# A new order of the front on TensorE: a round of eight large blocks, the maxima turned in another bank, the context split in halves

### Which function is being tuned?

```python
def _L0_xattn_ref(x, context, ...):          # x is layer-normed; 256 context rows, all of them "image" rows
    q = rms_norm(x @ w_q.T + b_q, g_q)       # 16 heads of 32
    k_img = rms_norm(ctx_img @ w_k_img.T + b_k_img, g_k_img)
    v_img = ctx_img @ w_v_img.T + b_v_img
    img_x = attention(q, k_img, v_img)       # softmax over 256 keys, per head
    return img_x @ w_o.T + b_o

def _L0_ffn_ref(hidden_states, ...):         # 2048 rows, 8 experts, the best 2 of each row
    logits = h @ router_weight.T + router_bias
    top_vals, top_idx = jax.lax.top_k(logits, 2)
    top_w = jax.nn.softmax(top_vals, axis=-1)
    ...                                      # gate, up, sigmoid, down for the chosen experts
    return jnp.einsum('te,eth->th', scores, expert_out)

x = x + _L0_xattn_ref(_layernorm(x), ctx, ...)
x = x + _L0_ffn_ref(_layernorm(x), ...)
```

### What does the change do?

- `AT`: another order for all steps, with a period of 200. On TensorE a round (200 numbers) now is: k0, m0, scores, x0, prob0, o0, x1, peak1, val0, o1, m1, r0, prob1, hk0, q0, bias0, peak2, k1, val1, m2, r1, prob2, hq0, q1, bias1, peak3, val2, v0, m3, hk1, router, prob3, hq1, v1, val3, rank, peak0. The groups of heads in it are those of the batch before the one that is projected; o, r, router and rank belong to the batch before that (two back), scores and bias to the one three back.
- A batch's steps now lie between 7 (x0; k0 has 2) and 737 (bias1).
- `BANK`: the maxima `m0` to `m3` turn in bank 5, not in 6. Bank 5 now also holds q0, q1, v1, o0, router and scores; bank 4 has k0, k1, v0, o1 and rank; bias0 and bias1 go to 6.
- The context is split in two halves of 128 rows (`A.ctx0`, `A.ctx1`, `G.ctx0`, `G.ctx1`), so that half `t` may be overwritten once `v0` or `v1` of the batch before is done, and k0 needs the first half alone.
- ScalarE's scaling waits for the selector only once (u = 2).
- `S.blank` for batches 0 and 1 stands before the load of batch 2; `S.resid` is later.

The diff, cut to its core:

```diff
-PERIOD = 100
+PERIOD = 200
 AT = {
-    "x0": -25, "x1": -19, "k0": -14, "q0": -11, "k1": 4, "q1": 5, "v0": 30, "v1": 35, "hk0": -2, "hq0": 9, "hk1": 24,
-    "hq1": 28, "peak0": 32, "peak1": 54, "peak2": 75, "peak3": 87, "m0": 37, "m1": 71, "m2": 82, "m3": 89, "prob0": 50,
...
+    "x0": 7, "x1": 43, "k0": 2, "q0": 74, "k1": 93, "q1": 137, "v0": 146, "v1": 184, "hk0": 73, "hq0": 134, "hk1": 161,
+    "hq1": 182, "peak0": 191, "peak1": 243, "peak2": 289, "peak3": 341, "m0": 205, "m1": 263, "m2": 302, "m3": 353,
+    "prob0": 226, "prob1": 265, "prob2": 327, "prob3": 373, "val0": 247, "val1": 297, "val2": 344, "val3": 385,
+    "o0": 426, "o1": 454, "r0": 464, "r1": 514, "router": 561, "rank": 585, "scores": 606, "bias0": 678, "bias1": 737,
+    "V.stats": -100, "V.hn0": -58, "V.hn1": 15, "V.xl0": 28, "V.xl1": 52, "V.nq0": 85, "V.nq1": 144, "V.lk0": 58,
+    "V.lq0": 117, "V.lk1": 159, "V.lq1": 193, "V.max0": 210, "V.max1": 247, "V.max2": 270, "V.max3": 326, "V.div0": 252,
+    "V.div1": 312, "V.div2": 356, "V.div3": 412, "V.res0": 444, "V.res1": 463, "V.row0": 447, "V.row1": 495,
+    "V.choose": 571, "V.place": 608, "V.weigh": 591, "V.base0": 684, "V.base1": 721, "A.xh0": 21, "A.xh1": 32,
+    "A.sq_k0": 12, "A.sq_q0": 89, "A.sq_k1": 117, "A.sq_q1": 154, "A.nk0": 24, "A.nk1": 137, "A.hk0": 62, "A.hq0": 130,
+    "A.hk1": 165, "A.hq1": 189, "A.v0": 182, "A.v1": 194, "A.m0": 212, "A.m1": 248, "A.m2": 301, "A.m3": 359,
+    "A.exp0": 222, "A.exp1": 281, "A.exp2": 333, "A.exp3": 388, "A.oh0": 267, "A.oh1": 332, "A.oh2": 368, "A.oh3": 414,
+    "A.r0": 457, "A.r1": 513, "A.gap": 568, "A.scores": 616, "G.xroot": -56, "G.root_k0": 48, "G.root_q0": 84,
+    "G.root_k1": 134, "G.root_q1": 136, "G.ol0": 270, "G.ol1": 336, "G.ol2": 352, "G.ol3": 451, "G.root2_0": 455,
+    "G.root2_1": 479, "G.slots": 582, "S.load": -149, "S.resid": 409, "S.out0": 671, "S.out1": 691, "S.blank": -117,
+    "A.ctx0": -44, "G.ctx0": -55, "A.ctx1": 4, "G.ctx1": -19,
 }
 ONCE = {
...
+    "V.gates": 437, "V.more": 201, "V.w3": 171, "fold": 179, "A.e0": 1750, "V.e0": 1754, "A.e1": 1761, "V.e1": 1764,
+    "A.e2": 1780, "V.e2": 1779, "S.e": 1649,
 }
 BANK = {...
-        "m0": 6, "val0": 7, "m1": 6, "val1": 7, "m2": 6, "val2": 7, "m3": 6, "val3": 7, "fold": 7,
-        "o0": 4, "r0": 6, "o1": 5, "r1": 6, "router": 4, "rank": 5, "scores": 4, "bias0": 5, "bias1": 4}
+        "m0": 5, "val0": 7, "m1": 5, "val1": 7, "m2": 5, "val2": 7, "m3": 5, "val3": 7, "fold": 7,
+        "o0": 5, "r0": 6, "o1": 4, "r1": 6, "router": 5, "rank": 4, "scores": 5, "bias0": 6, "bias1": 6}
...
-            def context_high(b):
+            def context_high(b, t):
                 P.wait_ge(S_("d_c"), 16 * (b + 1))
-                P.wait_ge(S_("proj"), 6 * b)
-                e.activation(cth[:], cr[:], ACT.Copy).then_inc(S_("ctx_hi"), 1)
+                P.wait_ge(S_("proj"), 6 * (b - 1) + 5 + t)
+                e.activation(half_of(cth, t), half_of(cr, t), ACT.Copy).then_inc(S_("ctx_hi"), 1)
```

More of the change, by code:

```diff
@@ L124 @@
                                    + [(step(i, "act"), 1, 0, ("s", i, 0)) for i in range(NT) if KIND[i] == "S"])]
-PERIOD = 100
+PERIOD = 200
 AT = {
[11 rows of a table removed]
-    "A.r1": 152, "A.gap": 166, "A.scores": 182, "G.ctx": -14, "G.xroot": -37, "G.root_k0": -13, "G.root_q0": -11,
-    "G.root_k1": 5, "G.root_q1": 35, "G.ol0": 84, "G.ol1": 106, "G.ol2": 107, "G.ol3": 133, "G.root2_0": 148,
-    "G.root2_1": 160, "G.slots": 166, "S.load": -67, "S.resid": 37, "S.out0": 178, "S.out1": 214, "S.blank": 64,
[13 rows of a table added]
+    "G.root2_1": 479, "G.slots": 582, "S.load": -149, "S.resid": 409, "S.out0": 671, "S.out1": 691, "S.blank": -117,
+    "A.ctx0": -44, "G.ctx0": -55, "A.ctx1": 4, "G.ctx1": -19,
 }
 ONCE = {
-    "A.w0": -74, "A.w1": -6, "A.w2": 4, "A.w3": 27, "V.w0": -41, "V.rows": -3, "V.first": 2, "V.w1": -1, "V.w2": 18,
-    "V.gates": 102, "V.more": 58, "V.w3": 48, "fold": 13, "A.e0": 796, "V.e0": 795, "A.e1": 806, "V.e1": 810,
-    "A.e2": 813, "V.e2": 825, "S.e": 766,
+    "A.w0": -25, "A.w1": 33, "A.w2": 107, "A.w3": 181, "V.w0": -18, "V.rows": 8, "V.first": 73, "V.w1": 55, "V.w2": 123,
+    "V.gates": 437, "V.more": 201, "V.w3": 171, "fold": 179, "A.e0": 1750, "V.e0": 1754, "A.e1": 1761, "V.e1": 1764,
+    "A.e2": 1780, "V.e2": 1779, "S.e": 1649,
 }
@@ L415, in xs_loads, with half_of @@
             return 16 * sum(len(rows(j)) for j in range(i % 3, i + 1, 3))
+        def half_of(tile, t):
+            return tile[:].rearrange("p (c n) -> p c n", c=C)[:, :, t * 128:(t + 1) * 128]
         def over_weights(P):
@@ L471, in project @@
                     ll = [ctl[:, c * S + t * 128:c * S + (t + 1) * 128] for c in range(C)]
-                    P.wait_ge(S_("ctx_lo"), b + 1)
+                    P.wait_ge(S_("ctx_lo"), 2 * b + t + 1)
                 w = W[name[0]]
@@ L510, in turn_max @@
                 bank_free(P, f"m{g}", b)
-                turn(bank[6], mx[:].rearrange("p t n -> p (t n)"), 2).then_inc(S_("m_turned"), 1)
+                turn(bank[5], mx[:].rearrange("p t n -> p (t n)"), 2).then_inc(S_("m_turned"), 1)
             def probs(b, g):
@@ L1204, in normalise @@
                 P.wait_ge(S_("root"), u + 1)
-                P.wait_ge(S_("sel_set"), 1)
+                if u == 2:
+                    P.wait_ge(S_("sel_set"), 1)
                 P.wait_ge(S_("h_turned"), u - 2)
@@ L1223, in max_copy @@
                 P.wait_ge(S_("logit"), 4 * b + g - 1)
-                e.activation(nm[g % 2][:], bank[6][:, 0:256], ACT.Copy).then_inc(emptied(f"m{g}", b)[0], 1)
+                e.activation(nm[g % 2][:], bank[5][:, 0:256], ACT.Copy).then_inc(emptied(f"m{g}", b)[0], 1)
             def probs(b, g):
@@ L1260, in scalar @@
                         weight_high(w)
-                for b in at(s, "A.ctx"):
-                    context_high(b)
+                for t in range(2):
+                    for b in at(s, f"A.ctx{t}"):
+                        context_high(b, t)
                 for t in range(2):
@@ L1378, in root, with context_low @@
                 e.tensor_tensor(dst, tmp, exponent, ALU.pow).then_inc(sem, 1)
[L1380 to L1383, removed]
+            def context_low(b, t):
+                P.wait_ge(S_("ctx_hi"), 2 * b + t + 1)
+                P.wait_ge(S_("proj"), 6 * (b - 1) + 5 + t)
+                e.tensor_tensor(half_of(ctl, t), half_of(cr, t), half_of(cth, t).bitcast(F32), ALU.subtract).then_inc(S_("ctx_lo"), 1)
             for s in range(FIRST, LAST):
-                for b in at(s, "G.ctx"):
-                    context_low(b)
+                for t in range(2):
+                    for b in at(s, f"G.ctx{t}"):
+                        context_low(b, t)
                 for b in at(s, "G.xroot"):
@@ L1473, in load_context @@
             def load_context(b):
-                P.wait_ge(S_("ctx_lo"), b)
+                P.wait_ge(S_("ctx_lo"), 2 * b)
                 e.dma_start(cr[:], ctxT[b]).then_inc(S_("d_c"), 16)
```

### What does the profiler show before the change?

The page is one execution under the profiler, slowest core; times in us unless marked ns, Lnnn a source line. Parts: engine busy times, 40 slices in busy tenths (PEclk is TensorE's granted clock), DMA queues, the critical chain, the costliest instruction groups (busy, mean ns, idle before and its releaser), DMA issues.

```text
span 922.3 us, 16319 instructions
## 1 busy us (share of the span) xinstructions
PE 813.1 (88%) x6494; PEld 634.0 (69%) x6494; DVE 638.0 (69%) x1274; ACT 431.8 (47%) x646; POOL 365.2 (40%) x337
## 2 busy tenths in 40 slices
PE   4889799897997989979866389999999999999995
PEld 3556667566675666756634288888888797979783
DVE  5655655646556566564574598988978788888892
ACT  4433343333333334333350166576666666666752
POOL 2112132321323203232121534747575775667432
PEclk9989999899998999989986599999999999999998
DMA  8094036161261612714410676878787876978753
GB/s 309 27 300 163 2 110 215 59 214 53 98 227 59 202 65 84 242 59 169 189 70 0 224 256 190 252 250 246 229 277 209 261 233 207 294 204 265 216 163 68
DMA packets 48461, 160.51 MB, mean 174 GB/s; under 512 B 5123, under 2 KB 5507, under 8 KB 38786
## 3 DMA queue, kind: packets, MB, share of 16 engines
q0 software_dynamic: 21232, 99.79, 34.5%
q1 hardware_dynamic: 27154, 59.69, 18.9%
HBM read 104.19 MB, written 57.10 MB: 175 GB/s over the span
## 4 chain that ended last, share of the span: by engine, by line
PE 48%; DMA 13%; DVE 11%; POOL 10%; issue 8%; ACT 8%; POOLq 0%; SPq 0%; DVEq 0%; ACTq 0%
DMA raw<-in_wga,wx 9%; PE bank L543 7%; POOL out L1450 6%; PE bank L453 6%; PE bank L479 5%; PE bank L480 5%; PE bank L481 5%; DVE el L1028 4%; PE quad L504 4%; ACT pt L1232 3%; PE quad L524 3%; POOL xs L1430 2%; PE bank L446 2%; PE bank L448 2%; PE bank L447 2%
## 5 line engine op out<-in xcount | busy, mean ns | idle before, releaser
L1255 ACT ACTIVATE eh<-raw 128x2048 fp32r<-128x2048 f32 x72 | 137.2, 1911 | 83.6 <-DMA raw<-in_wga,wx 67.2
L1028 DVE TENSOR_TENSOR el<-raw,eh 128x2048 fp32r<-128x2048 f32 x72 | 164.6, 2287 | 14.0 <-ACT eh L1255 13.3
L685 PE MATMUL quad<-xh,eh 128*128 128x256 f32 x480 | 138.7, 289 | 2.2 <-DVE el L1028 2.2
L687 PE MATMUL quad<-xh,el 128*128 128x256 f32 x480 | 136.2, 284 | 0.0
L686 PE MATMUL quad<-xl,eh 128*128 128x256 f32 x480 | 135.5, 282 | 0.0
L855 DVE TENSOR_REDUCE mx<-quad 128x8 f32<-128x2048 f32 x32 | 73.3, 2291 | 55.3 <-PE quad L504 55.3
L1450 POOL DMA_INDIRECT out<-ys,ti x39 | 88.3, 2264 | 57.4 <-ACT ys L1343 38.6
L685 PEld LDWEIGHTS quad<-xh,eh 128*128 128x128 f32 x480 | 91.0, 190 | 2.4 <-issue 2.4
L686 PEld LDWEIGHTS quad<-xl,eh 128*128 128x128 f32 x480 | 91.8, 191 | 0.0
L687 PEld LDWEIGHTS quad<-xh,el 128*128 128x128 f32 x480 | 90.7, 189 | 0.0
L1232 ACT ACTIVATE pt<-quad 128x2048 f32<-128x2048 f32 x32 | 60.1, 1879 | 36.8 <-PE quad L528 36.8
(11 more groups left out here) (231 smaller groups left out, 1968.0 us busy)
## 6 DMA issues: line engine op xcount, KB each, us to landing
hs<-wh SPq DMA_DIRECT2D x16, 2084.0 KB, 15.4
xt<-in_x SPq DMA_DIRECT2D x8, 512.0 KB, 5.5
cr<-in_ctxT SPq DMA_DIRECT2D x8, 512.0 KB, 4.1
xb<-in_x SPq DMA_DIRECT2D x8, 512.0 KB, 6.1
out<-xb SPq DMA_DIRECT2D x16, 256.0 KB, 2.0
pt<-in_w SPq DMA_DIRECT2D x3, 1024.0 KB, 6.1
raw<-in_wgb SPq DMA_DIRECT2D x1, 1028.0 KB, 8.3
pt<-in_w SPq DMA_DIRECT2D x4, 256.0 KB, 6.0
```

The source lines that it names most:

```text
L685: e.matmul(o, lh, xh[p][:, c, :], start=c == 0, stop=False)
L687: done = e.matmul(o, ll, xh[p][:, c, :], start=False, stop=c == C - 1)
L1028: e.tensor_tensor(wl[p][:, part, :], raw[part][:, 0:GW], wh[p][:, part, :].bitcast(F32), ALU.subtract).then_inc(S_(f"e_lo{part}"), 1)
L1255: e.activation(wh[p][:, part, :], raw[part][:, 0:GW], ACT.Copy).then_inc(S_(f"e_hi{part}"), 1)
```

### How fast was the old version?

| what | value |
|---|---|
| median of 3 runs | 923.29 us (920.74 to 924.88) |
| the profiled execution's own time | 924.09 us |
| its span, first to last instruction | 922.3 us |
| busy: PE, DVE, ACT, POOL | 813.1, 638.0, 431.8, 365.2 us |
| mean granted TensorE clock | 0.942 of full speed |
| chain that ended last, by engine | PE 48%, DMA 13%, DVE 11%, POOL 10% |

### Faster or slower?

Faster: a run takes 4.0% less time than it did.

The changed kernel takes 885.78 us (885.06 to 886.51, four runs) against 922.01 us for the kernel before on the same chip: a ratio of 0.9603 (0.9575 to 0.9631). The forecast was 885, with 872 to 910 as its range. The profiled execution took 886.26 us, its span is 884.3.

The account below looks back on a forecast made before the run. TensorE was taken to bound the front, with exponential waits and low clock to win back. Rounds of 51.5 us and the two ends put the last o0 at 445.5, 39.4 us earlier: 885 us, range 872 to 910.

Parts of the forecast that it names:

- The split of a round: Front's round of 58.0 us: TensorE work of 50.0 us at 2.4 GHz, 8 us of waits and low clock.
- The walk's waits: TensorE waits left in one new round, followed through all queues: sum 1.5 us, largest 0.75 before scores.
- The beginning: Start of the front, before round 1: six projections precede the first peak, so round 1 begins at about 41 us.
- The last stretch: From the last batch's peak0 to its o0, with little work beside its attention: 53.5 us, o0 at 445.5.
- Exponential 3: Last exponential of the last batch, behind four chains and the split of the first experts' weights: ends 44 us after peak0.
- signs named beforehand: Observations listed as right or wrong, such as rounds of 51 to 52.5 us, clock 0.99 or more, no exponential waits.
- The upper bounds of a round: Steady round with each wait of the walk at its largest: near 55.5 us, giving 911 us in all.
- Parts costed at nothing: Context halves, dropped selector wait and blank rows ahead of batch 2's load: no cost taken; blanks at most 10 us once.
- The clock still falls: Rival: small waits bring TensorE to 1.2 GHz, 3.3 us a round come back, 905 us; chance 0.14.
- GpSimd holds the round: Rival: scatter, root and ol3 queue before o0, which waits 3 us more; round 54.5, 904 us; chance 0.11.
- Slower: Rival: o0 5.6 us late each round breaks even at 57.1; beyond it, 58.5 a round, 934 us; chance 0.06.
- Nothing left: Rival: the planned order closes without waits, 50.0 us a round, 875 us; chance 0.06.

Follow-up runs that it names:

- e9: Kernel before, order untouched, with spare matmuls into free bank 4 ahead of the waits of peak1 and peak2 from the second batch on: 920.57 us.
- e3: Changed kernel with scores behind prob0, o0 one step later, and the copy of m0 ahead of the square of k0 on ScalarE: 885.82 us.
- e5: Changed kernel with both scores moved behind prob0 and the scatter moved behind the last low part (ol3) on GpSimd: 881.08 us.
- e2: Changed kernel with the context whole again, at the place of its second half (after v1): 902.91 us.
- e6: Changed kernel with o0 moved behind val0, so that exponential 0 has only x1 beside it: 897.93 us.
- e1: Changed kernel with the maxima back in bank 6, all else as changed: 906.10 us.
- e7: The new order alone: changed kernel with the maxima in bank 6 and the context whole: 913.01 us.
- e4: Changed kernel with the scatter moved behind the last low part (ol3) on GpSimd: 881.95 us.

### Why was the prediction right, step by step?

**The bound and what can be won.** The split of a round into 50.0 us of work and 8 of waits and low clock held: 49.55 busy at full clock after, 50.1 in the filled kernel before. Not right was to treat low clock and waits as two separate gains: e9 shows that in the old order the first alone gives 0.8 us of its 3.3. Here both came with the new order.

**The walk's waits.** Scores 0.77 (0.75 forecast), router 0.40 (0.3), o0 0.61 (0.25), prob1 and prob2 nothing (0.1 each): 1.78 against 1.5. The scatter started 0.4 us after k0's start, as forecast. ol3 was done at 7.1 (6.9) and TensorE was at o0 at 6.55 (6.65), so the wait of o0 is the term that was too small. No exponential is waited for in a round. e3 and e5 agree with waits that lie in series.

**The sums.** Rounds 2 to 7 took 308.3 us (307.5 forecast), round 1 42.75 (43.5). The beginning was 2.7 us later than I had it (43.73 against 41): x1 and hk0 of the first batch each wait 1.50 us for VectorE's low part, which the walk through the steady round left out. The last stretch took 55.1 (53.5). Exponential 3, for which TensorE waits 5.52 us, ended 44.2 after the last peak0 (44 forecast). The excess lies behind it: its values took 3.6 us at 1.2 GHz and not 2.7, a figure read from a stretch that was only in part at the low clock, and the rank (0.3) was left out. So the front won 35.1 us and not 39.4. The total met the forecast within a microsecond partly by luck: the profiled execution had an expert part 2.9 us shorter than that of before, and the medians (922.01, or 923.29 for the runs shown before) leave 1.1 to 2.4 us beyond the front. Two of the signs named beforehand came out against it: more than 54 us in the last stretch, and one round of 52.98 us at 0.97. The upper bounds of a round add up to 55.8 us, not 55.5; that would have put the upper end of the rounds alone near 913 and changes nothing here.

**Parts costed at nothing.** The blanks' transfers and the dropped wait cost nothing that shows. The halves of the context cost nothing, but e2 shows that they are not a neutral part: without them the new order loses 17 us. The same for the bank (18 us). The prediction took the kernel as a whole and so needed neither price. That the experts take as long as before is not settled by these runs.

**The rivals.** *The clock still falls*: not in general. The waits of 0.40, 0.61 and 0.77 us leave it at 1.00 in four rounds of five. One of five falls to 0.97 and costs 1.6 us, half of what the rival said for every round. The fall came while TensorE was busy, 2.00 of 2.00 us; the last idle time before it, the router's 0.40 us, lay 3 us back and stands in the other rounds too. In e6 a wait of 1.00 us left the clock at 1.00 as well. By the rule of the Trainium skill ("TensorE: Matmul & The Clock Gate", A second HAM failure mode: psum-queue depth-cycling) small idles can swing it; these traces don't agree for waits of this size. *GpSimd holds the round*: the place is right, the wait is 0.61 us and not 3. *Slower*: o0 would have had to be 5.6 us late; e6 and e1 are late at other places, with rounds up to 54.8, and still win; even 54.1 to 55.6 (e7) wins 1.2%. *Nothing left*: 1.8 us of waits remain; the rounds of e4 and e5 without low clock come to 50.3 to 50.8.

### What carries over to other kernels?

Cut the trace at a repeating instruction, take the tensor engine's busy time at full clock as the floor of a round, and walk the new queue from there wait by wait. A wait removed is worth something only if nothing stands behind it in the same series: three removals here moved the wait to the next place. An order may need its helpers: which bank a small transposition shares, and how soon half a tile may be overwritten, were together worth more than the order alone.

### What did the runs show that I had not expected?

A low part on GpSimd that takes 0.71 to 0.74 us took 2.46 when it ran beside VectorE's split of an expert weight; it ends 0.6 us after that operation does, a little less than its own length. GpSimd's time line and VectorE's, in the changed kernel:

```profile
432.74 2.46 POOL L1411 TENSOR_TENSOR ol<-of,oh 128x256 fp32r<-128x256 f32 x1 [9.61 <-ACT oh L1246]
...
449.07 0.74 POOL L1411 TENSOR_TENSOR ol<-of,oh 128x256 fp32r<-128x256 f32 x1
```

```profile
432.32 2.29 DVE L1033 TENSOR_TENSOR el<-raw,eh 128x2048 fp32r<-128x2048 f32 x1
```

The Trainium skill ("SBUF — State Buffer", SBUF: two separate sides) says that a VectorE operation with two operands in SBUF and one of GpSimd that reads SBUF shut each other out for a whole instruction; this row agrees, though no run here parted the two. The kernel before has the same once: there a low part that started 1.2 us into such a split took 1.64 us and again ended 0.6 us after it. And TensorE's clock fell to 0.50, for some 3 us, in stretches without idle time behind matmuls of 8 columns, in none to five of the five rounds of a profiled execution. Whether the order around them decides that isn't shown: executions of one kernel differ too.
